# Layer statistics moved ahead of two stage boundaries, half of a normalisation moved to ScalarE, and the last attention output shared by two engines

## The chip, the cores and the metric

The program runs on the 8 cores of one Trainium2 chip, four cores on each of two dies. Every core works on its own part and exchanges nothing with the others. Each core has five engines with queues of their own: TensorE (PE, with its weight loads as PEld), VectorE (DVE), ScalarE (ACT), GpSimd (POOL) and SyncE (SP). The metric is the device time of the slowest core in microseconds (us); lower is better.

## What is computed

Four sequences of 1024 tokens with 128 features pass a feed-forward mixture ("ffn"), a causal attention with 16 heads, and the same ffn again, each behind a layer norm and each added back to x. The reference, cut:

```python
x = x + 0.5 * ffn(layernorm(x), Wc, bc, W1, b1, W2, b2)
x = x + attention(layernorm(x), gamma, w_q, w_kv, null_kv, q_scale, k_scale, w_out)
x = x + 0.5 * ffn(layernorm(x), Wc, bc, W1, b1, W2, b2)

def layernorm(x):            # over the 128 features
    m = mean(x); v = mean((x - m) ** 2)
    return (x - m) / sqrt(v + 1e-5)

def ffn(z):                  # groups of 32 tokens, 32 experts x 4 sets
    logits = einsum('bntd,des->bntes', z, Wc) + bc + tie
    perm = logits == max(logits over t)
    inner = relu(einsum over perm, W1 + b1)
    return einsum over (W2 inner + b2), perm

def attention(xn):           # two learned "null" keys and values per head
    q, k, v = xn @ w_q, split(xn @ w_kv);  q, k = l2norm(q) * q_scale, l2norm(k) * k_scale
    a = softmax(8 * q k^T - slope * distance, causal)
    return concat_heads(a v) @ w_out
```

## The kernel before

A sequence belongs to two cores. Each holds all 1024 tokens of it as 8 tiles of 128 tokens (tile t is `x[:, t, :]`, tokens on partitions), runs the first ffn on all 8, and then attention and the second ffn on its own 4 tiles only. Heads are worked in 8 pairs.

The three stages are three `nc.Block`s. A block ends with a barrier: each engine of the next block starts only when every engine has finished its instructions of the block before. Within a block each engine has its own instruction list, written out by hand for ffn and by four step tables for attention; semaphores tie the lists together.

*First seam (ffn to attention).* VectorE adds the last two halves of the ffn's result to x (L380). Behind the barrier it takes the statistics of all 8 tiles (`tile_stats`: 8 BN_STATS at L70, a wait for itself, 8 BN_AGGR at L74), the variance (L1008), an inverse root of eight short steps (L42 to L49), and normalises 8 tiles into `zn` (L1013, a view of the buffer `a_prob`), releasing TensorE after tiles 0 to 3 and again after tiles 4 to 7. TensorE meanwhile turns the null keys (L791, L792), multiplies them by the query weights (L795), and issues `keep_clock`: ten products of the identity with itself that nobody reads (L82, two records each). Then it transposes `zn` (L801). ScalarE copies null values (L891) and `null_wh` (L894), then turns the transposed tokens into `xh` (L898); VectorE makes `xl` (L1020). The first projection (L763) needs both halves of both.

*Second seam (attention to the second ffn).* For the last head pair TensorE's order is: attention times values for slots 0, 1 and 3 (L735), a transposition of the null probabilities (L810), slot 2 (L735), the product of the null values (L816), and the output product (L744: slots 0 to 3, for each the two heads of the pair, into two PSUM banks). L744 waits for ScalarE's copy of the values (`oT`, L843). VectorE copies the transposed null probabilities (L1024), adds the null product to x (L950), and then adds each slot's two heads, scaled by 1/sum: eight instructions (L957). Behind the barrier the second ffn has VectorE's statistics of 4 tiles (L70, L74), the inverse root, and the normalisation (L335), while TensorE issues 19 such identity products (L82) before it transposes (L201).

Of the kernel before, what the change touches and what calls it, by code (L numbers as in the profile page):

```python
# [17 lines left out]
ALU = mybir.AluOpType  # L18
ACT = mybir.ActivationFunctionType
AX = mybir.AxisListType  # L20
P = 128
# [63 lines left out]
def ffn(nc, x, tiles, ident, tie, weights, loaded, pre, opening=None):  # L85
# [10 lines left out]
    PARTS = 2  # L96
# [11 lines left out]
    with ExitStack() as ctx:  # L108
# [7 lines left out]
        bn = sb("bn", [P, tiles, 6])  # L116
# [43 lines left out]
        y_full = sem("y_full")  # L160

# [163 lines left out]
        def _(dve):  # L325
# [3 lines left out]
            tile_stats(nc, dve, step, x, tiles, bn, mv)  # L329
# [44 lines left out]
            for i in range(1, tiles, 2):  # L374
                dve.wait_ge(rt_full, i + 1)
                nc.vector.tensor_copy(Rt[:, i, :, :], ps[i % 4][:, :].rearrange("p (g d) -> p g d", g=PER)).then_inc(rt_by[1], 1)  # L376
            for q in range(PARTS):

                dve.wait_ge(y_full, q + 1)
                nc.vector.scalar_tensor_tensor(x[:, part(q), :], ps[4 + q][:, 0:SIZE * P].rearrange("p (t d) -> p t d", t=SIZE), 0.5, x[:, part(q), :], ALU.mult, ALU.add)  # L380
# [36 lines left out]
def attention(nc, x, ident, small, wh, wl, dist, shared):  # L417
# [11 lines left out]
    with ExitStack() as ctx:  # L429
# [47 lines left out]
        bn = sb("bn", [P, NK, 6])  # L477
        mv = sb("mv", [P, NK, 2])
        var = sb("var", [P, NK])
        rstd = sb("rstd", [P, NK])  # L480
        tmp = sb("tmp", [P, NK])
        tmp2 = sb("tmp2", [P, NK])

# [6 lines left out]
        zn_ready = sem("zn_ready")  # L490
# [105 lines left out]
        last_banks = [4, 1]  # L596

# [60 lines left out]
        def _(pe):  # L658
# [35 lines left out]
            def run(s, pair):  # L694
# [24 lines left out]
                if s[0] == "PV":  # L719
# [13 lines left out]
                    for j in range(keys):  # L733
                        for h in range(2):
# [4 lines left out]
                if s[0] == "Y":  # L739
                    pe.wait_ge(o_copied, pair + 1)  # L740
                    both = [fill_bank(s, pair, h) for h in range(2)]
                    for t in range(SLOTS):
# [33 lines left out]

            def null_part():
# [20 lines left out]
            for q in range(NK // 4):  # L798
                pe.wait_ge(zn_ready, q + 1)
# [4 lines left out]
            last_values = [s for s, pair in turns(pe_steps) if s[0] == "PV" and pair == HP - 1][-1]  # L804
            for s, pair in turns(pe_steps):
                if (s, pair) == (last_values, HP - 1):
                    pe.wait_ge(null_scaled, HP)
                    k = last_banks[0]
                    pe.wait_ge(freed[k], fill_count[k])
                    nc.tensor.transpose(ring[k][:, 0:P], null_all[:, :, :], ident[:, :]).then_inc(null_turned, 1)  # L810
                run(s, pair)
                if (s, pair) == (last_values, HP - 1):
# [3 lines left out]
                    nc.tensor.matmul(ring[k][:, :], nullT[:, :], nvo[:, :, :], start=True, stop=True).then_inc(null_out, 1)  # L816

        @block.scalar
        def _(act):
# [72 lines left out]
            ins.then_inc(nvb_ready, 1)  # L892
            act.wait_ge(null_w_full, 1)
            nc.scalar.copy(null_wh[:, :], ring[idle][:, 0:2 * NULL * HP]).then_inc(null_wh_ready, 1)  # L894
            for q in range(2):
                act.wait_ge(zT_full, q + 1)

                nc.scalar.activation(in_key_order(xh, q), by_slot(ring[turning[q]]), ACT.Copy, scale=gcol[:, 0:1]).then_inc(high_made, 1)  # L898

            act_first = [s for s, pair in turns(act_steps) if s[0] in ("QOc", "QXc") and pair == 0]  # L900
            for s, pair in turns(act_steps):
                run(s, pair)
                if (s, pair) == (act_first[-1], 0):
# [4 lines left out]
                    ins.then_inc(nvo_ready, 1)  # L908

        @block.vector  # L910
        def _(dve):
            def run(s, pair):
# [28 lines left out]
                if s[0] == "Yd":  # L941
                    h = s[1]
                    k, bank = bank_of(("Y",), h)
                    if h == 0:
# [3 lines left out]
                        if pair == HP - 1:  # L948
                            dve.wait_ge(null_out, 1)
# [309 lines left out]
```

## Time and profile before

| | us |
|---|---|
| median of 3 runs | 278.23 (277.83 to 279.46) |
| the profiled execution | 277.42 |
| its span, slowest core (core 6) | 275.7 |
| spans of the 8 cores | 272.4 to 275.7 |
| TensorE / VectorE / ScalarE / GpSimd busy on core 6 | 238.2 / 195.5 / 163.5 / 102.8 |

A busy engine in these views is one that has an instruction in flight. A timeline row is a group of like instructions: start, time from the first start to the last end, engine, line, operation, what it writes and reads, and in brackets how long the engine was idle ahead of it and what ended that. A row of stretches gives busy time per engine and, third from the right, the granted TensorE clock as a share of 2.4 GHz (0.50 is 1.2 GHz). Matmul ends are modelled, so a group's last end lies up to 0.3 us behind the start of the next.

### The profile page before, as it was taken

What the parts mean: (1) busy time and instruction counts of PE and PEld (TensorE: products, weight loads), DVE (VectorE), ACT (ScalarE), POOL (GpSimd) and SP (SyncE); (2) the same over time, 40 slices, a digit from 0 to 9 for tenths busy, and PEclk for the clock granted to TensorE, in tenths of its full rate; (3) what the DMA queues carried; (4) which work ended last, traced back from release to release, by engine and by line L of the source; (5) the groups of instructions that cost most, each with busy time, mean ns of one, the idle gap of its engine ahead of it and who ended that gap; (6) DMA issues with size and microseconds to landing.
All of it is one profiled execution on the core that took longest, in us unless ns stands there. A gap on an engine that the chain in (4) does not pass through costs nothing. (4 is left out here: it accounts for less than half of the span.)

```text
span 275.7 us, 7281 instructions; the slowest of 8 cores (272.4 to 275.7 us)
## 1 busy us (share of the span) xinstructions
PE 238.2 (86%) x2727; PEld 209.9 (76%) x2727; DVE 195.5 (71%) x528; ACT 163.5 (59%) x414; POOL 102.8 (37%) x266
## 2 busy tenths in 40 slices
PE   6487468988966999999999999999999979687693
PEld 6456367588855888988988988889889869476682
DVE  1759328575759778989899799799798783566253
ACT  7115482343363885958959959859679664233601
POOL 7051627310073745547537437456462000130000
PEclk9959959968976899999999999999999999999799
DMA  4798910000000000000000000000000000000001
GB/s 94 163 295 291 335 37 0 2 1 2 0 0 1 0 2 2 1 4 4 0 2 2 0 2 2 1 5 0 2 0 4 2 0 2 0 2 1 6 0 42
DMA packets 4100, 9.05 MB, mean 33 GB/s; under 512 B 1504, under 2 KB 3296, under 8 KB 3680
## 3 DMA queue, kind: packets, MB, share of 16 engines
q1 hardware_dynamic: 4064, 8.58, 10.6%
q8 instruction: 22, 0.36, 0.6%
q14 instruction: 14, 0.11, 0.1%
HBM read 8.31 MB, written 0.26 MB: 31 GB/s over the span
## 5 line engine op out<-in xcount | busy, mean ns | idle before, releaser
L834 ACT ACTIVATE a_prob<-a_prob,a_neg_max 128x1024 f32<-128x1024 f32 (+3 forms) x64 | 52.7, 826 | 26.8 <-DVE a_neg_max L934 26.8
L934 DVE CUSTOM_DVE_ANT_0 a_prob<-a_ring,dist,a_null_min 128x512 f32<-128x512 f32 (+1 forms) x64 | 44.6, 736 | 6.5 <-PE a_ring L709 6.4
L717 PE MATMUL a_ring<-ident,a_prob 128*128 128x128 f32 x320 | 41.1, 276 | 1.6 <-DVE a_probT L920 1.6
L717 PEld LDWEIGHTS a_ring<-ident,a_prob 128*128 128x128 f32 x320 | 35.7, 142 | 5.5 <-issue 3.2
L735 PE MATMUL a_outT<-a_probT,a_v 128*64 128x128 f32 x640 | 36.9, 274 | 0.0
L735 PEld LDWEIGHTS a_outT<-a_probT,a_v 128*64 128x64 f32 x640 | 34.7, 137 | 2.8 <-issue 2.7
L827 ACT COPY a_probT<-a_ring 128x512 f32<-128x512 f32 (+1 forms) x56 | 26.3, 564 | 8.0 <-PE a_ring L717 8.0
L600 POOL TENSOR_TENSOR a_unit<-a_vectors,a_rnorm 128x512 f32<-128x512 f32 x22 | 22.4, 1046 | 20.0 <-DVEq L992 18.8
L624 POOL TENSOR_TENSOR a_square<-a_vectors 128x512 f32<-128x512 f32 x21 | 21.9, 1042 | 17.5 <-ACT a_vectors L855 15.0
L763 PE MATMUL a_ring<-wh,a_xh 128*128 128x256 f32 (+2 forms) x72 | 25.2, 350 | 1.2 <-DVE a_xl L1020 1.2
L920 DVE COPY a_probT<-a_ring 128x512 f32<-128x512 f32 (+1 forms) x40 | 21.8, 578 | 5.8 <-PE a_ring L717 5.8
L705 PE MATMUL a_ring<-a_kh,a_qh 64*128 64x512 f32 (+1 forms) x96 | 20.7, 424 | 3.3 <-DVE a_kl L1003 1.8
L765 PE MATMUL a_ring<-wh,a_xl 128*128 128x256 f32 (+2 forms) x72 | 22.2, 308 | 0.0
L764 PE MATMUL a_ring<-wl,a_xh 128*128 128x256 f32 (+2 forms) x72 | 22.0, 305 | 0.0
L82 PEld LDWEIGHTS f_ps<-ident 128*128 128x128 f32 x116 | 15.9, 221 | 6.3 <-issue 3.9
L934 DVE CUSTOM_DVE_ANT_0 a_prob<-a_ring,dist,a_half_min 128x512 f32<-128x512 f32 (+1 forms) x32 | 20.4, 675 | 0.3 <-PE a_ring L709 0.3
L82 PE MATMUL f_ps<-ident 128*128 128x128 f32 x116 | 16.1, 305 | 5.0 <-PEq L429 2.7
L1003 DVE SCALAR_TENSOR_TENSOR a_kl<-a_ring,key_scale,a_kh 128x512 fp32r<-128x512 f32 x16 | 12.0, 751 | 9.0 <-ACT a_kh L878 9.0
L957 DVE SCALAR_TENSOR_TENSOR x<-a_ring,a_rtotal,x 128x128 f32<-128x128 f32 x64 | 17.9, 344 | 0.4 <-PE a_ring L744 0.4
L237 PE MATMUL f_ps<-f_hb,w 128*128 128x128 f32 x128 | 18.0, 312 | 0.0
L707 PE MATMUL a_ring<-a_kl,a_qh 64*128 64x512 f32 (+1 forms) x96 | 18.0, 367 | 0.0
L709 PE MATMUL a_ring<-a_kh,a_ql 64*128 64x512 f32 (+1 forms) x96 | 17.9, 364 | 0.0
(171 smaller groups left out, 489.5 us busy)
## 6 DMA issues: line engine op xcount, KB each, us to landing
w<-in_W SPq DMA_DIRECT2D x2, 2048.0 KB, 13.5
w_all<-in_w_qkv SPq DMA_DIRECT2D x1, 1728.0 KB, 22.1
x<-in_x SPq DMA_DIRECT2D x1, 512.0 KB, 5.2
wo<-in_w_out SPq DMA_DIRECT2D x1, 512.0 KB, 18.2
dist<-in_dist SPq DMA_DIRECT2D x1, 512.0 KB, 22.6
wqT<-in_w_qT SPq DMA_DIRECT2D x1, 512.0 KB, 23.5
out_x<-x SPq DMA_DIRECT2D x1, 256.0 KB, 2.8
wc<-in_Wc SPq DMA_DIRECT2D x1, 64.0 KB, 4.0
```

The source lines that it names most:

```text
L82: nc.tensor.matmul(out, ident[:, :], ident[:, :], start=True, stop=True)
L600: ops.tensor_tensor(unit[:, g, :, :, :], vectors[:, g, :, :, :], rnorm[:, g, :, :].unsqueeze(3).to_broadcast([P, 4, 2, DH]), ALU.mult).the ...
L624: nc.gpsimd.tensor_tensor(square[:, g, :, :, :], part, part, ALU.mult).then_inc(squared[g], 1)
L717: ins = nc.tensor.transpose(bank[:, P * (j % 4):P * (j % 4) + P], prob[t][:, h, P * j:P * j + P], ident[:, :])
L735: ins = nc.tensor.matmul(outT[own[h], P * t:P * t + P], v[r][:, j, own[h]], probT[t][:, h, P * j:P * j + P], start=(j == 0), stop=(j == ke ...
L763: nc.tensor.matmul(out, xh[:, c], high, start=True, stop=False)
L764: nc.tensor.matmul(out, xh[:, c], low, start=False, stop=False)
L765: ins = nc.tensor.matmul(out, xl[:, c], high, start=False, stop=True)
L827: nc.scalar.copy(probT[t][:, h, c:e], bank[:, 0:e - c]).then_inc(freed[k], 1)
L834: nc.scalar.activation(p, p, ACT.Exp, bias=neg_max[a][:, t, h:h + 1], scale=-1.0, accum_out=row_sum[a][:, t, h:h + 1]).then_inc(exp_done[t ...
L920: nc.vector.tensor_copy(probT[t][:, h, c:e], bank[:, 0:e - c]).then_inc(freed[k], 1)
L934: nc.vector.tensor_tensor_reduce(out=prob[t][:, h, first:end], in0=bank[:, 0:end - first], in1=dist[:, N - wide(t) + first:N - wide(t) + e ...
```

## The change

It touches three things.

1. `tile_stats` is split. BN_STATS of x now stand at the end of the stage that produces x, on VectorE, ahead of the block's barrier; the next stage only aggregates. For the first seam these are 8 instructions behind both L380 additions; for the second, 4 instructions between and behind the last additions of attention. The very first layer norm is as it was.
2. Tiles 4 to 7 of attention's `zn` are made by ScalarE in two passes (subtract the mean, then scale), tiles 0 to 3 by VectorE as before. VectorE makes the negated means (`nm`) in one instruction more.
3. For the last head pair the null transposition moves into the middle of slot 3, the null product ahead of slot 2, and the output product is split: slots 0 and 1 fill the two old banks, slots 2 and 3 two more. VectorE scales and adds head 0, ScalarE scales head 1 into `scaled`, and VectorE adds that two slots at a time.

```diff
-def tile_stats(nc, dve, step, x, tiles, bn, mv):
-    for t in range(tiles):
-        ins = nc.vector.bn_stats(bn[:, t, :], x[:, t, :])
-    ins.then_inc(step, 1)
-    dve.wait_ge(step, 1).then_inc(step, -1)
+def aggregate(nc, dve, step, tiles, bn, mv):
     for t in range(tiles):
         ins = nc.vector.bn_aggr(mv[:, t, :], bn[:, t, :])
...
 # end of the ffn, VectorE
+            def statistics(dve, q):
+                dve.wait_ge(x_added, q + 1)
+                for t in range(SIZE * q, SIZE * q + SIZE):
+                    nc.vector.bn_stats(bn_next[:, t, :], x[:, t, :])
             for q in range(PARTS):
                 dve.wait_ge(y_full, q + 1)
-                nc.vector.scalar_tensor_tensor(x[:, part(q), :], ...)
+                nc.vector.scalar_tensor_tensor(x[:, part(q), :], ...).then_inc(x_added, 1)
+                if bn_next is not None and q:
+                    statistics(dve, q - 1)
+            if bn_next is not None:
+                statistics(dve, PARTS - 1)
...
 # attention, TensorE
                     for j in range(keys):
+                        if (s, pair) == (last_values[-2], HP - 1) and j == keys // 2:
+                            null_turn()
...
+            def last_product(both):
+                for h in range(2):
+                    k = more_banks[h]
+                    pe.wait_ge(freed[k], fill_count[k])
+                for t in range(SLOTS):
+                    for h in range(2):
+                        bank = both[h][1] if t < 2 else ring[more_banks[h]]
+                        ins = nc.tensor.matmul(bank[:, P * t:P * t + P], oT[own[h], ...], wo[own[h], HP - 1, :], start=True, stop=True)
...
 # attention, ScalarE
+            act.wait_ge(nm_ready, 1)
+            for t in range(NK // 2, NK):
+                ins = nc.scalar.activation(zn[:, t, :], x[:, t, :], ACT.Identity, bias=nm[:, ...])
+            ins.then_inc(zn_centred, 1)
             act.wait_ge(null_w_full, 1)
             nc.scalar.copy(null_wh[:, :], ...)
+            act.wait_ge(zn_centred, 1)
+            act.wait_ge(rstd_ready, 1)
+            for t in range(NK // 2, NK):
+                ins = nc.scalar.activation(zn[:, t, :], zn[:, t, :], ACT.Copy, scale=rstd[:, t:t + 1])
+            ins.then_inc(zn_ready[1], 1)
...
+            def scale_last_head(act):      # at the end: wait for the bank, 2 x ACT.Copy with scale, twice
...
 # attention, VectorE, last pair
+                for u in range(2):
+                    ...                    # wait for slots 2u, 2u+1
+                    for t in range(2 * u, 2 * u + 2):
+                        ins = nc.vector.scalar_tensor_tensor(x[:, t, :], (bank, more)[u][...], rtotal[...], x[:, t, :], ALU.mult, ALU.add)
+                    ins.then_inc(h_added, 1)
+                    if u:
+                        statistics(dve, 0)
+                    dve.wait_ge(h_added, u + 1)
+                    dve.wait_ge(h_scaled, u + 1)
+                    nc.vector.tensor_tensor(x[:, two, :], x[:, two, :], scaled[:, two, :], ALU.add).then_inc(x_added, 1)
+                statistics(dve, 1)
```

VectorE at the first seam, before (`f_` is the first ffn, `a_` attention; the two branches are the block boundary):

```order
L376 COPY f_Rt<-f_ps 128x512 x4
L380 SCALAR_TENSOR_TENSOR x<-f_ps,x 128x512 x2
L108 UNCONDITIONAL_BRANCH
L910 UNCONDITIONAL_BRANCH
L70 BN_STATS a_bn<-x 128x6 x8
L74 BN_AGGR a_mv<-a_bn 128x2 x8
L1008 TENSOR_SCALAR a_var<-a_mv 128x8
```

And now:

```order
L380 COPY f_Rt<-f_ps 128x512 x4
L391 SCALAR_TENSOR_TENSOR x<-f_ps,x 128x512 x2
L386 BN_STATS bn_a<-x 128x6 x8
L104 UNCONDITIONAL_BRANCH
L978 UNCONDITIONAL_BRANCH
L70 BN_AGGR a_mv<-bn_a 128x2 x8
L1106 TENSOR_SCALAR a_var<-a_mv 128x8
L1107 TENSOR_SCALAR a_nm<-a_mv 128x4
```

All eight BN_STATS have moved from behind the block boundary to ahead of it, behind both additions.

TensorE at the end of attention, before (`a_outT` is the bank of the values, L82 the identity products of the second ffn):

```order
L735 MATMUL a_outT<-a_probT,a_v 64x128 x28
L810 MATMUL a_ring<-ident,a_null_all 128x128
L735 MATMUL a_outT<-a_probT,a_v 64x128 x12
L816 MATMUL a_ring<-a_nvo,a_nullT 128x512
L744 MATMUL a_ring<-wo,a_oT 128x128 x8
L429 UNCONDITIONAL_BRANCH
L191 UNCONDITIONAL_BRANCH
L82 MATMUL f_ps<-ident 128x128 x19
```

And now:

```order
L761 MATMUL a_outT<-a_probT,a_v 64x128 x20
L854 MATMUL a_ring<-ident,a_null_all 128x128
L761 MATMUL a_outT<-a_probT,a_v 64x128 x8
L861 MATMUL a_ring<-a_nvo,a_nullT 128x512
L761 MATMUL a_outT<-a_probT,a_v 64x128 x12
L814 MATMUL a_ring<-wo,a_oT 128x128 x8
L444 UNCONDITIONAL_BRANCH
L190 UNCONDITIONAL_BRANCH
L78 MATMUL f_ps<-ident 128x128 x19
```

The null product (L816, now L861) has moved from behind the last values product to ahead of it; the output product now follows the values directly.

VectorE at the end of attention, now (before, these were one L950, eight L957 and, behind the boundary, four L70):

```order
L1078 TENSOR_TENSOR x<-x,a_ring 128x512
L1090 SCALAR_TENSOR_TENSOR x<-a_ring,a_rtotal,x 128x128 x2
L1096 TENSOR_TENSOR x<-x,a_scaled 128x256
L1090 SCALAR_TENSOR_TENSOR x<-a_ring,a_rtotal,x 128x128 x2
L1103 BN_STATS bn<-x 128x6 x2
L1096 TENSOR_TENSOR x<-x,a_scaled 128x256
L1103 BN_STATS bn<-x 128x6 x2
L444 UNCONDITIONAL_BRANCH
L323 UNCONDITIONAL_BRANCH
L70 BN_AGGR f_mv<-bn 128x2 x4
```

Four scaled additions, two plain additions and four BN_STATS now stand ahead of the boundary where eight scaled additions stood.

## Rows read from the trace of the kernel before

**Rows 1.** The page's first line: span of the slowest core.

```profile
span 275.7 us, 7281 instructions; the slowest of 8 cores (272.4 to 275.7 us)
```

**Rows 2.** Timeline of core 6, first seam: start, us, engine, line, operation, [idle before].

```profile
54.18 1.32 DVE L380 SCALAR_TENSOR_TENSOR x<-f_ps,x 128x512 f32<-128x512 f32 x2
...
55.80 1.65 DVE L70 BATCH_NORM_STATS2 a_bn<-x 128x6 f32<-128x128 f32 x8 [0.30 <-PEq L108]
55.80 0.24 PE L791 MATMUL a_outT<-ident,nkn 64*128 64x64 f32 x1 [1.06 <-PEq L108]
...
56.55 2.72 PE L795 MATMUL a_ring<-a_null_keys,wqT 128*128 128x4 f32 x16 [0.44 <-ACT a_null_keys L884]
...
57.60 0.64 DVE L74 BATCH_NORM_AGGREGATE a_mv<-a_bn 128x2 f32<-128x6 f32 x8
...
59.12 4.61 PE L82 MATMUL a_ring<-ident 128*128 128x128 f32 x20
...
59.60 0.19 ACT L894 CAST a_null_wh<-a_ring 128x32 fp32r<-128x32 f32 x1
...
61.23 2.14 DVE L1013 TENSOR_SCALAR a_prob<-x,a_mv,a_rstd 128x128 f32<-128x128 f32 x8
...
63.53 1.44 PE L801 MATMUL a_ring<-ident,a_prob 128*128 128x128 f32 x8
...
66.85 0.30 PE L763 MATMUL a_ring<-wh,a_xh 128*128 128x128 f32 x1 [1.21 <-DVE a_xl L1020]
```

**Rows 3.** Timeline of core 0, the same seam.

```profile
54.77 1.32 DVE L380 SCALAR_TENSOR_TENSOR x<-f_ps,x 128x512 f32<-128x512 f32 x2
...
64.01 0.66 PE L801 MATMUL a_ring<-ident,a_prob 128*128 128x128 f32 x4 [0.37 <-DVE a_prob L1013]
...
66.32 0.30 PE L763 MATMUL a_ring<-wh,a_xh 128*128 128x128 f32 x1 [0.98 <-DVE a_xl L1020]
```

**Rows 4.** Stretches of core 6; the granted clock stands third from the right.

```profile
57.00:58.00 1.00, 1.00 (x9) 1.00 (x9) 0.85 (x9) 0.94 (x6) 0.00 (x0) 0.76 0.02 8
...
64.00:65.00 1.00, 1.00 (x9) 1.00 (x8) 0.00 (x0) 0.43 (x1) 0.00 (x0) 0.83 0.00 0
```

**Rows 5.** Stretches of core 0.

```profile
59.00:60.00 1.00, 1.00 (x6) 1.00 (x6) 0.56 (x4) 0.93 (x7) 0.00 (x0) 0.51 0.00 0
...
62.00:63.00 1.00, 1.00 (x9) 0.88 (x7) 1.00 (x5) 0.00 (x0) 0.00 (x0) 0.78 0.00 0
```

**Rows 6.** Timeline of core 6, second seam.

```profile
230.21 3.28 PE L735 MATMUL a_outT<-a_probT,a_v 128*64 128x128 f32 x56
...
232.38 0.22 POOL L655 TENSOR_TENSOR a_null_all<-a_null_prob,a_rtotal 128x16 f32<-128x16 f32 x1 [0.32 <-DVE a_rtotal L940]
...
235.14 1.13 PE L816 MATMUL a_ring<-a_nvo,a_nullT 128*128 128x512 f32 x2
235.26 0.59 ACT L843 COPY a_oT<-a_outT 128x512 f32<-128x512 f32 x1 [3.85 <-PE a_outT L735]
...
236.19 1.16 PE L744 MATMUL a_ring<-wo,a_oT 64*128 64x128 f32 x16
...
237.46 2.29 DVE L957 SCALAR_TENSOR_TENSOR x<-a_ring,a_rtotal,x 128x128 f32<-128x128 f32 x8 [0.37 <-PE a_ring L744]
...
240.07 4.48 PE L82 MATMUL f_ps<-ident 128*128 128x128 f32 x38 [2.71 <-PEq L429]
...
241.09 0.38 DVE L74 BATCH_NORM_AGGREGATE f_mv<-f_bn 128x2 f32<-128x6 f32 x4
...
245.30 0.95 PE L201 MATMUL f_ps<-ident,f_z 128*128 128x128 f32 x4 [0.75 <-DVE f_z L335]
```

**Rows 7.** Timeline of core 5, second seam, the same identity products.

```profile
238.71 6.11 PE L82 MATMUL f_ps<-ident 128*128 128x128 f32 x38 [2.71 <-PEq L429]
```

**Rows 8.** Timeline of core 6 behind the first seam: prices of like instructions.

```profile
70.22 0.43 DVE L974 TENSOR_TENSOR a_square<-a_vectors 128x256 f32<-128x256 f32 x1 [0.19 <-ACT a_vectors L869]
...
73.06 1.15 ACT L907 ACTIVATE a_nvo<-a_outT,blk 128x128 f32<-128x128 f32 x4
```

More of the change, by code:

```diff
@@ L82, in keep_clock, with ffn @@
         nc.tensor.matmul(out, ident[:, :], ident[:, :], start=True, stop=True)
-def ffn(nc, x, tiles, ident, tie, weights, loaded, pre, opening=None):
+def ffn(nc, x, tiles, ident, tie, weights, loaded, pre, opening=None, bn=None, bn_next=None):
     wc, bcol, w1, b1, w2, b2 = weights
@@ L115, in ffn @@
         permT = sb("permT", [P, tiles, P])
-        bn = sb("bn", [P, tiles, 6])
+        measured = bn is not None
+        if not measured:
+            bn = sb("bn", [P, tiles, 6])
         mv = sb("mv", [P, tiles, 2])
@@ L327, in _ @@
                 opening["vector"](dve)
-            tile_stats(nc, dve, step, x, tiles, bn, mv)
+            if not measured:
+                for t in range(tiles):
+                    ins = nc.vector.bn_stats(bn[:, t, :], x[:, t, :])
+                ins.then_inc(step, 1)
+                dve.wait_ge(step, 1).then_inc(step, -1)
+            aggregate(nc, dve, step, tiles, bn, mv)
             nc.vector.tensor_scalar(var[:, :], mv[:, :, 1], EPS, None, ALU.add).then_inc(step, 1)
@@ L596, in attention @@
         last_banks = [4, 1]
+        more_banks = [k for k in range(RING) if k not in last_banks and k not in banks['Y',]][:2]
         def normalise(ops, g):
@@ L775, in run @@
                     ins.then_inc(full[k], 1)
+            def last_product(both):
[5 more added lines that the diff above has]
+                        bank = both[h][1] if t < 2 else ring[more_banks[h]]
+                        ins = nc.tensor.matmul(bank[:, P * t:P * t + P], oT[own[h], P * t:P * t + P], wo[own[h], HP - 1, :], start=True, stop=True)
+                        if t == 1:
+                            ins.then_inc(full[both[h][0]], 1)
+                        if t == 3:
+                            ins.then_inc(more_full, 1)
             def null_part():
@@ L1008, in _, with statistics @@
+            def statistics(dve, u):
+                dve.wait_ge(x_added, u + 1)
+                for t in range(2 * u, 2 * u + 2):
+                    nc.vector.bn_stats(bn_next[:, t, :], x[:, t, :])
+            aggregate(nc, dve, step, NK, bn, mv)
             nc.vector.tensor_scalar(var[:, :], mv[:, :, 1], 1.0 + EPS, EPS * EPS, ALU.mult, ALU.add).then_inc(step, 1)
+            nc.vector.tensor_scalar(nm[:, :], mv[:, NK // 2:NK, 0], -1.0, None, ALU.mult).then_inc(nm_ready, 1)
             dve.wait_ge(step, 1).then_inc(step, -1)
@@ L1015, in _ @@
+            ins.then_inc(zn_ready[0], 1)
             dve.wait_ge(null_wh_ready, 1)
```

92 lines of the change are left out of this document (64 added, 28 removed).

## Prediction

> **What bounds the kernel now.** The span is 275.7 us [rows 1] against 277.42 for the whole execution, so 1.7 lie around it; the change can only move the span. I looked at the spans and clocks of the cores first, then at the timeline of each seam on the slowest core, then at the same seam on the other cores, then at the granted clock there. The chain of waits on the page reaches back into the last stage only and says nothing of the seams.
>
> *First seam.* VectorE's last additions end at 54.18 + 1.32 = 55.50. All engines start the next stage at 55.80: VectorE 0.30 after its own last instruction, TensorE after an idle 1.06 put down to the boundary [rows 2]. So the boundary waits for VectorE, and whatever VectorE does ahead of it holds up everyone. Behind it two chains run. VectorE: statistics 1.65, aggregation at 57.60, inverse root, normalisation from 61.23 at 2.14 / 8 = 0.27 a tile, so tiles 0 to 3 are done at 62.30 and all eight at 63.37. TensorE: null keys, L795, then ten identity products that read nothing of x, from 59.12 for 4.61; only then, at 63.53, the transposes, with no wait noted ahead of them [rows 2]. On the slowest core the tokens are thus ready 1.2 us before TensorE comes to them: **TensorE's own list ends last, not the statistics**. Its clock was granted in full up to about 57.5, at half (1.2 GHz) until about 64.3, while it had been idle or on tiny products ahead of that [rows 4]. On core 0 the half-rate stretch is shorter, about 59.0 to 62.4 [rows 5]; there the two chains tie, TensorE waiting 0.37 for tiles 4 to 7 [rows 3]. From the first L380 to the first projection it is 12.67 on core 6 [rows 2] and 11.55 on core 0 [rows 3]; cores 5 and 7 are like core 6, 1 to 4 like core 0.
>
> *Second seam.* TensorE: values of slots 0, 1, 3 from 230.21, slot 2, the null product at 235.14, the output product at 236.19. ScalarE's copy of the values runs at 235.26 for 0.59, beside the null product, so that product costs the path only some 0.3 (235.85 to 236.19). VectorE starts 1.27 after the output product began, works 2.29, and the boundary opens at 240.07, 3.88 after the output product's start. Behind it TensorE's identity products take 4.48 (to 244.55) and the transposes wait another 0.75 for VectorE until 245.30 [rows 6].
>
> **The change, first seam (term A).** Eight BN_STATS go from behind the boundary to ahead of it. They cannot hide in VectorE's wait for the second addition: they stand behind both additions in its list. So the boundary opens 8 x 0.206 = 1.65 later, at 57.45, for TensorE, ScalarE, GpSimd and VectorE alike [rows 2]. VectorE itself is where it was: its aggregation starts at 57.45 instead of 57.60, 0.15 won since it need not wait for its own statistics, less up to 0.1 for the added negated means. TensorE's list behind the boundary is unchanged and all of it moves by 1.65: transposes at 63.53 + 1.65 = 65.18. Nothing hides that; what hid the statistics before was exactly these idle-time products.
>
> Half of the normalisation on ScalarE: its null copies end at 59.60, now 61.25; four centrings at 1.15 / 4 = 0.29 [rows 8] reach 62.4, `null_wh` 62.6, four scalings 63.8, with two waits for itself of up to 0.15 some 64.1. TensorE comes to tiles 4 to 7 after its first four transposes, near 65.9. The handover costs nothing while TensorE is that late, and wins nothing; if that cover goes, ScalarE is the last (rival 1). By the Trainium skill (ScalarE: Activation LUTs, Rules for kernel authors) additions and multiplications belong on VectorE, not ScalarE; rows agree, since ScalarE's two passes over four tiles take 2.3 where VectorE's one takes 1.07, and by that rule (all eight tiles on VectorE, done near 63.3) the sum would be the same on core 6, where neither is late, and rival 1 would come out 0.8 earlier.
>
> So A = +1.65 on a core whose clock behaves as on core 6. Bounds: TensorE is idle or on tiny products 1.65 longer, so more cores may get core 6's pattern; a core of core 0's kind that falls into it pays 12.67 - 11.55 + 1.65 = +2.77. A core of core 6's kind that gets core 0's pattern pays 11.55 + 1.65 - 0.37 - 12.67 = +0.2. I take +1.65, the row of the slowest core.
>
> **Second seam (term B).** Four steps.
> (1) The null transposition moves to the middle of slot 3. Forty of the 56 records of the values product [rows 6] end near 230.21 + 40/56 x 3.0 = 232.35; the null probabilities are ready at 232.60 [rows 6]. TensorE, which did not wait before, stands about 0.3.
> (2) The null product (235.14 to 236.19, 1.05) goes ahead of slot 2. VectorE's addition of it was hidden before (0.37 of wait ahead of L957 [rows 6]), so bringing it forward wins nothing, but it no longer lies beside ScalarE's copy: slot 2 ends 1.3 later, the copy at 237.2, the output product at about 237.2 instead of 236.19: +1.0. Bounds +0.75 (no stall in step 1) to +1.1.
> (3) From the output product to the boundary. VectorE may start after half of it, near 0.8 instead of 1.27. It then has four scaled additions (2.29 / 2 = 1.14), two plain ones at 0.43 [rows 8], four BN_STATS at 0.206 [rows 2], and up to two waits for its own writes at 0.15: 3.1 to 3.2. ScalarE's two scalings of 0.29 run beside VectorE's two. With 0.32 to the boundary that is 4.2 instead of 3.88: +0.3 (0 to +0.4). VectorE gave four scaled additions away (1.14) and took back 0.86 + 0.82.
> (4) Behind the boundary VectorE aggregates at once: its statistics and wait, 241.09 - 240.07 = 1.0, are gone. The boundary opens 1.0 + 0.3 = 1.3 later, at 241.4, so VectorE is +0.3 in all. But TensorE's 4.48 of identity products start at 241.4 and end at 245.85, after VectorE's tokens (245.30 + 0.3): the products become the last here too, +0.55 for the transposes; the short wait VectorE still causes inside the group goes, some 0.1.
> B = +0.5. Low end 0 (boundary only +0.75 later). High end +1.3: on core 5 these products ran longer, 6.11, and already ended last [rows 7], so it pays the whole delay of the boundary.
>
> **Sum.** 1.65 + 0.5 = +2.15 on the profiled 277.42 gives 279.57; the median of the runs is 0.81 above the profiled one, so **280.4**. Ends: +0.2 + 0 gives 278.4, +2.77 + 1.3 gives 282.3. What changes under 0.5% (1.39 us) a measurement of this kernel can hardly tell from none.
>
> **Rivals.**
> *Rival 1, not slower: TensorE keeps its full clock at the first seam.* Then L795, 2.57 on core 6 with the part from 57.5 on at half clock, takes about 0.95 + 1.62 / 2 = 1.8, and the products about 4.61 / 2 = 2.3 [rows 2, 4]; from a boundary at 57.45, with L795 0.75 behind it, they end near 62.3. Now ScalarE's tiles at 64.1 are the last, and with 66.32 - 64.01 = 2.31 from the last four transposes to the projection [rows 3] that is 66.4 on core 6: -0.45, or +0.7 against a core of core 0's kind. With B it gives 278.3 to 279.4. It decides from the point where TensorE reaches tile 4 before 64.1. For it: the clock does differ from core to core. Against: all eight cores fell to half clock there with an idle stretch 1.65 shorter. Chance 0.12.
> *Rival 2: the second seam does what it was cut for.* If the moved null steps fill time in which TensorE would have stood anyway, the output product is not later, the boundary is +0.3, the products end at 244.85 and VectorE's tokens come near 244.6: B = -0.4, in all 279.5. Against: the timeline shows no wait of TensorE ahead of the null product [rows 6]. Chance 0.12.
> *Rival 3: half clock for longer.* +2.77 and +1.3 on the same core: 282.3. The extra idle time speaks for it, that only cores 2 and 5 ran the second products slowly [rows 7] against it. Chance 0.11. The Trainium skill (TensorE: Matmul & The Clock Gate, What's actually happening) says that the slow clock is the default and activity releases it, at moments not tied to the kernel's start; that cores 0 and 6 differ agrees, and by it this rival is open in any run.
>
> **How the numbers follow.** The forecast has 0.65, rivals 0.12, 0.12 and 0.11. The forecast and rival 3 lie above +0.5%, but for some 0.03 of the forecast's low end; rivals 1 and 2 lie within it, but for 0.03 where clock and second seam both go well: faster 0.03, same 0.24, slower 0.73. The range leaves out the lowest part of rival 1 and the top of rival 3: 278.6 to 282.0.
>
> **What would show it.** Right: the boundary 1.95 after L391's last addition ends; aggregation straight behind it; the identity products ending after VectorE's tiles on nearly all cores; 13 to 14.5 us from the first L391 to the first projection; the copy of the values starting about 6.35 after the values product of slot 0, where it was 235.26 - 230.21 = 5.05; no wait for VectorE ahead of the second ffn's first transpose. Wrong: if TensorE starts the next stage while VectorE still has BN_STATS to do, if the products end well before the normalised tiles, or if the output product starts no later than before.

## The result, and the profile after

The changed kernel takes 284.01 us (median of 5 runs, 280.79 to 285.40), the kernel before, on the same chip, 278.47 (5 runs). The ratio is 1.0171 with a 95% interval of 1.0129 to 1.0214: **slower by 1.7%**, 4.8 us. The sign was forecast with 0.73; the time, 280.4 with a range of 278.6 to 282.0, was not: the median lies 2 us above the range. The ratios here leave out slow executions (of these, the run of 285.40, over 1.5% above the fastest); the two medians are 5.5 us apart. A later repetition (`e5_again`) gave 283.27 and 1.0186 (1.0140 to 1.0232).

The profiled execution is the fastest of the five, 280.79. The first view shows the span and the granted clock of each core:

```profile
core 0: 278.5 us, clock 0.944
core 1: 279.0 us, clock 0.926
...
core 6: 279.1 us, clock 0.932
core 7: 276.8 us, clock 0.945
```

Before it was 272.4 to 275.7 us. Every core takes longer here, not only the slowest. Next the timeline of core 6 at the first seam, answering to [rows 2]:

```profile
55.67 1.32 DVE L391 SCALAR_TENSOR_TENSOR x<-f_ps,x 128x512 f32<-128x512 f32 x2
...
56.91 1.63 DVE L386 BATCH_NORM_STATS2 bn_a<-x 128x6 f32<-128x128 f32 x8
...
58.84 0.64 DVE L70 BATCH_NORM_AGGREGATE a_mv<-bn_a 128x2 f32<-128x6 f32 x8 [0.30 <-PEq L104]
58.84 0.24 PE L834 MATMUL a_outT<-ident,nkn 64*128 64x64 f32 x1 [2.61 <-PEq L104]
...
59.59 3.06 PE L838 MATMUL a_ring<-a_null_keys,wqT 128*128 128x4 f32 x16 [0.44 <-ACT a_null_keys L930]
...
62.51 4.62 PE L78 MATMUL a_ring<-ident 128*128 128x128 f32 x20
62.60 1.11 DVE L1112 TENSOR_SCALAR a_prob<-x,a_mv,a_rstd 128x128 f32<-128x128 f32 x4 [0.24 <-DVEq L39]
...
64.02 1.28 ACT L948 ACTIVATE a_prob<-a_prob,a_rstd 128x128 f32<-128x128 f32 x4
...
66.92 1.09 PE L844 MATMUL a_ring<-ident,a_prob 128*128 128x128 f32 x8
...
69.88 0.30 PE L792 MATMUL a_ring<-wh,a_xh 128*128 128x128 f32 x1 [1.21 <-DVE a_xl L1119]
```

The statistics hold the boundary up as worked out: TensorE is idle for 2.61 ahead of it where it was 1.06. The tokens are ready at 63.71 (VectorE) and 65.30 (ScalarE), but TensorE's identity products occupy it until 66.9. From the first L391 to the first projection it is 14.21; it was 12.67 on this core.

What I had not taken for granted is the other cores. Stretches of core 0, the core on which the half clock was short before [rows 5]:

```profile
60.00:61.00 1.00, 1.00 (x6) 1.00 (x6) 0.51 (x4) 0.93 (x7) 0.00 (x0) 0.50 0.03 8
...
65.00:66.00 1.00, 1.00 (x6) 1.00 (x6) 0.00 (x0) 0.04 (x1) 0.00 (x0) 0.50 0.00 0
```

The granted clock is 0.50 in both stretches: on this core the half clock lasts from 59.4 to 66.2 and covers most of the identity products (62.72 to 66.87). On core 0 the same distance went from 11.55 to 14.21, +2.66. Six of the eight cores show 14.14 to 14.22, one 13.97, one 15.27.

The second seam on core 6, answering to [rows 6]:

```profile
233.75 2.40 PE L761 MATMUL a_outT<-a_probT,a_v 128*64 128x128 f32 x40
...
236.19 0.14 PEld L854 LDWEIGHTS a_ring<-ident,a_null_all 128*128 128x128 f32 x1 [0.27 <-POOL a_null_all L679]
236.19 0.33 PE L854 MATMUL a_ring<-ident,a_null_all 128*128 128x128 f32 x1
...
237.47 1.13 PE L861 MATMUL a_ring<-a_nvo,a_nullT 128*128 128x512 f32 x2
...
240.11 0.59 ACT L889 COPY a_oT<-a_outT 128x512 f32<-128x512 f32 x1 [5.16 <-PE a_outT L761]
240.75 1.16 PE L814 MATMUL a_ring<-wo,a_oT 64*128 64x128 f32 x16 [0.68 <-ACT a_oT L889]
...
244.81 0.38 DVE L70 BATCH_NORM_AGGREGATE f_mv<-bn 128x2 f32<-128x6 f32 x4 [0.31 <-PEq L444]
244.81 5.96 PE L78 MATMUL f_ps<-ident 128*128 128x128 f32 x38 [2.90 <-PEq L444]
244.91 1.80 POOL L182 MEMSET f_hb<- 128x2048 f32 x1
...
245.34 1.40 DVE L334 TENSOR_SCALAR f_var<-f_mv 128x4 f32<-128x4 f32 x1
...
249.38 1.11 DVE L339 TENSOR_SCALAR f_z<-x,f_mv,f_rstd 128x128 f32<-128x128 f32 x4 [0.15 <-DVEq L39]
...
250.61 0.60 PE L200 MATMUL f_ps<-ident,f_z 128*128 128x128 f32 x4
```

TensorE now stands 0.68 for ScalarE's copy, and the output product begins 7.00 behind the values product (240.75 less 233.75) instead of 5.98. Two things are new behind the boundary. The identity products take 5.96 where they took 4.48, with the granted clock at half:

```profile
245.00:246.00 1.00, 1.00 (x5) 1.00 (x6) 0.85 (x4) 0.93 (x1) 1.00 (x1) 0.50 0.02 8
246.00:247.00 1.00, 1.00 (x7) 1.00 (x6) 0.85 (x2) 1.00 (x2) 0.72 (x1) 0.50 0.00 0
```

It is so on all eight cores (5.96 to 6.11); before only cores 2 and 5 had it. And VectorE's variance, `f_var`, takes 1.40 for four numbers a partition and ends with GpSimd's memset of `hb` (246.74 and 246.71). From the aggregation to the normalisation VectorE now takes 4.57 where it took 3.56, so the 1.0 that it gained by having its statistics behind it is gone again.

The same distances as means over the eight cores of one execution each, in us. First seam: first addition to the first projection; second seam: last pair's values product to the second ffn's logits; middle and last stage: what lies between and behind.

| | first seam | middle | second seam | last stage |
|---|---|---|---|---|
| before | 11.97 | 162.72 | 16.15 | 28.89 |
| after | 14.30 | 162.88 | 17.82 | 27.90 |
| difference | +2.33 | +0.16 | +1.67 | -0.99 |

One us comes back in the last stage: before, six cores had a half-clock stretch from about 257 on; after, one has.

These are +3.2 in the mean core. The table leaves out what lies ahead of the first seam. There the execution after is another 0.9 longer (first addition at 55.20 in the mean, before at 54.31), though the change has nothing in that stage; in the traces of the twelve other runs it is 54.65 to 55.39, so this is the draw of one execution and not the change.

The time rose by 4.8, and what the mean core does not explain is spread between the cores. In `e5_again` the mean span of the cores was 278.40 against 274.87 before (+3.53; 5 and 18 executions); the slowest core's 281.84 against 276.78 (+5.06): the slowest stood 1.9 above the mean before and 3.4 after.

### The profile page after: what moved, and what is told of

Read it like the earlier page. It is cut to its first block and busy times, and to the rows that moved or that the text cites. A ratio compares the mean times of both kernels' runs of the same rounds, so it can differ in the third digit from the quotient of the medians.

```text
span 279.1 us, 7291 instructions; the slowest of 8 cores (276.7 to 279.1 us)
## 1 busy us (share of the span) xinstructions
PE 239.5 (86%) x2727; PEld 211.3 (76%) x2727; DVE 195.5 (70%) x523; ACT 167.2 (60%) x426; POOL 102.7 (37%) x266
## 5 line engine op out<-in xcount | busy, mean ns | idle before, releaser
L78 PEld LDWEIGHTS f_ps<-ident 128*128 128x128 f32 x116 | 16.6, 229 | 6.5 <-issue 4.1
L78 PE MATMUL f_ps<-ident 128*128 128x128 f32 x116 | 16.8, 313 | 5.2 <-PEq L444 2.9
L236 PEld LDWEIGHTS f_ps<-f_hb,w 128*128 128x128 f32 x128 | 17.1, 220 | 0.1
```

What stands on the lines that cost most here:

```text
L78: nc.tensor.matmul(out, ident[:, :], ident[:, :], start=True, stop=True)
L236: ins = nc.tensor.matmul(r_bank(j)[:, P * k:P * k + P], w2[:, e, :], h, start=True, stop=True)
```

## The experiments

The theory after the result: the products that keep TensorE's clock end last at both seams, and a later boundary costs its delay plus what the half clock adds. The rival: moved work itself (statistics, ScalarE's half, the null steps) ends last. Seam lengths below are means over the eight cores of the profiled execution.

### One part at a time

**The first seam's statistics alone**, on the kernel before:

```diff
@@ ffn, VectorE, behind both additions to x
+for q in range(PARTS):
+    dve.wait_ge(x_added, q + 1)
+    for t in range(SIZE * q, SIZE * q + SIZE):
+        nc.vector.bn_stats(bn_next[:, t, :], x[:, t, :])
@@ attention, VectorE
-tile_stats(nc, dve, step, x, NK, bn, mv)
+for t in range(NK):
+    ins = nc.vector.bn_aggr(mv[:, t, :], bn[:, t, :])
+ins.then_inc(step, 1)
```

> The kernel before with one part of the change: the eight statistics of the first seam ahead of the boundary, nothing else. Theory (the boundary opens 1.65 us later, TensorE's own list and its half-rate stretch move and grow with it): first addition to first projection about 14.2 us on nearly all cores (before: 11.55 or 12.67), the second seam as before, in all +1.5 to +2.5 us. Rival (ScalarE's half of the normalisation is what costs at the first seam): this kernel has none of it, so 12.7 us or less and no change in the time.

Measured: 281.42 (280.52 to 283.12), ratio 1.0106 (1.0065 to 1.0147). First seam 14.11, second 16.32. The statistics alone make the first seam what it is in the whole change (14.30). The second seam is not edited here; four cores had its identity products at half clock in this execution, where two had before.

**ScalarE's half alone**, on the kernel before:

```diff
@@ attention, VectorE
-for q in range(NK // 4):
-    for t in range(4 * q, 4 * q + 4):
+nc.vector.tensor_scalar(nm[:, :], mv[:, NK // 2:NK, 0], -1.0, None, ALU.mult).then_inc(nm_ready, 1)
...
+for t in range(NK // 2):
@@ attention, ScalarE
+for t in range(NK // 2, NK):
+    ins = nc.scalar.activation(zn[:, t, :], x[:, t, :], ACT.Identity, bias=nm[:, t - NK // 2:t - NK // 2 + 1])
...
+for t in range(NK // 2, NK):
+    ins = nc.scalar.activation(zn[:, t, :], zn[:, t, :], ACT.Copy, scale=rstd[:, t:t + 1])
```

> The kernel before with another part alone: tiles 4 to 7 normalised by ScalarE in two passes, the statistics behind the boundary as before. Theory: no loss; 12.66 us from first addition to first projection on cores whose identity products run at half clock, about 11.2 instead of 11.55 on the others; in all 0 to -0.4 us. Rival (the handover to ScalarE costs): tiles 4 to 7 come last, the first projection 0.5 to 1 us later than before.

Measured: 278.75, ratio 0.9997 (0.9971 to 1.0023). The first seam was 11.28 on three cores, 12.45 on one and 12.67 on four: a core with the short half-clock stretch gains 0.27 (11.55 before), where VectorE's last tiles ended last; the others gain nothing.

**The second seam alone** (the changed kernel with the first seam as before):

```diff
-ffn(nc, x, TILES, ident, tie, weights, (choice_loaded, experts_loaded), "f1_", opening, bn_next=bn_a)
+ffn(nc, x, TILES, ident, tie, weights, (choice_loaded, experts_loaded), "f1_", opening)
@@ attention, VectorE
+for t in range(NK):
+    ins = nc.vector.bn_stats(bn[:, t, :], x[:, t, :])
+ins.then_inc(step, 1)
+dve.wait_ge(step, 1).then_inc(step, -1)
@@ attention, ScalarE
-for t in range(NK // 2, NK):
-    ins = nc.scalar.activation(zn[:, t, :], x[:, t, :], ACT.Identity, bias=nm[:, t - NK // 2:t - NK // 2 + 1])
...
```

> The kernel before with the second seam's part alone (null steps moved, last output shared with ScalarE, the four statistics ahead of the boundary); the first seam as before. Theory: the output product 7.0 us behind the start of the last pair's values product (before 6.0), the boundary 11.1 behind it (before 9.9), the second ffn's identity products at half clock on most cores, its logits 17.7 behind (before 16.0): +1.0 to +1.7 us in all. Rival (only the first seam costs): within 0.5 us of before.

Measured: 279.13, ratio 1.0009 (0.9989 to 1.0030). Its second seam is 17.83 on every core, as in the whole change, and its last stage 27.74, no core with the stretch at 257: 1.68 lost, 1.15 given back. In the mean span of the cores the three parts have +2.53, -0.30 (ScalarE's half) and +0.88, together 3.11, within 0.5 of the change's +3.53. In the slowest core they have +2.92, -0.09 and +0.28, together 3.11, against +5.06 (five executions of the change, on another chip). **The parts come near the whole in the mean core and not in the slowest.** In the repetition's profiled execution the slowest core (span 282.8, clock 0.915) had a first seam of 14.22, a middle of 164.88, a second seam of 18.83 and a last stage of 28.96, so it was late in the last three (163.17, 18.04 and 28.00 in that execution's mean). Why one core collects so much is not shown.

**The change again**, without an edit, beside the next kernel on one chip:

> The changed kernel once more, beside the others of this group. What is asked is its time: the profiled execution of it was 280.8, three other runs of it 284. By the sums of the seams (first seam +2.3 on the mean core, second +1.7, of which about 1.0 comes back in the last stage) it should stand 3 us above the kernel before, near 282; if the seams hurt each other further on, near 284.

Measured: 283.27, ratio 1.0186 (1.0140 to 1.0232), nearer the second expectation. The mean core has what the seams add up to, and the slowest core has more (above).

**The null steps in their old order**, the rest of the change kept:

```diff
@@ attention, TensorE, last pair, in the middle of slot 3's values
-if (s, pair) == (last_values[-2], HP - 1) and j == keys // 2:
-    null_turn()
@@ ahead of and behind slot 2's values
+null_turn()
+run(s, pair)
 pe.wait_ge(nullT_ready, 1)
...
 nc.tensor.matmul(ring[k][:, :], nullT[:, :], nvo[:, :, :], start=True, stop=True).then_inc(null_out, 1)
-run(s, pair)
```

> The changed kernel with TensorE's null steps of the last pair in the old order (transposition ahead of slot 2, null product behind it, beside ScalarE's copy); all else as changed. Theory (the null product lost its cover): the output product 6.0 us behind the start of the values product instead of 7.0, the boundary 10.0 instead of 11.1, the logits 16.0 to 16.9 instead of 17.8: 1 us below the changed kernel on each core. Rival (the order is free, the lateness comes from the shared output and the statistics): 7.0 stays, no change.

Measured: 281.75, ratio 1.0126 (1.0101 to 1.0151). The output product is back at 5.98 behind the values product; the boundary opens 10.07 behind it instead of 11.06 and the second seam is 16.63. The moved null steps cost 1.0 at the boundary. The statistics and the shared output together cost the other 0.2 (9.86 before).

### The clock itself

**Identity products ahead of both boundaries**, so that TensorE does not stand idle there, the change kept whole:

```diff
@@ ffn, TensorE, last instruction of the first ffn
+keep_clock(nc, ident, ps[7][:, 0:P], 10)
@@ attention, TensorE, last instruction
+keep_clock(nc, ident, ring[6][:, 0:P], 11)
```

> The changed kernel plus identity products that nobody reads at the end of TensorE's list of the stage before each boundary (10 ahead of the first, 11 ahead of the second), in time in which it was idle; the boundaries open as late as in the changed kernel. If the loss is the clock falling while TensorE idles: no half-rate stretch at the seams, 11.9 to 12.9 us at the first (14.2 in the changed kernel), logits 16.5 behind the values product at the second (17.7), in all 3 to 4 us below the changed kernel. If the loss is the lateness of the boundary alone: 13.2 to 14.2 and 17.2 to 17.7, under 1.5 us below it.

Measured: 279.50, ratio 1.0031 (1.0005 to 1.0056). Core 6 at both seams:

```profile
61.66 2.48 PE L78 MATMUL a_ring<-ident 128*128 128x128 f32 x20
64.04 0.66 PE L846 MATMUL a_ring<-ident,a_prob 128*128 128x128 f32 x4
65.60 0.66 PE L846 MATMUL a_ring<-ident,a_prob 128*128 128x128 f32 x4 [0.91 <-ACT a_prob L952]
...
241.58 4.48 PE L78 MATMUL f_ps<-ident 128*128 128x128 f32 x38 [0.30 <-PEq L446]
241.68 1.81 POOL L182 MEMSET f_hb<- 128x2048 f32 x1
242.11 1.41 DVE L336 TENSOR_SCALAR f_var<-f_mv 128x4 f32<-128x4 f32 x1
...
246.81 0.44 PE L200 MATMUL f_ps<-ident,f_z 128*128 128x128 f32 x2 [0.75 <-DVE f_z L341]
```

Nothing was taken away, the first boundary is even later than in the change (3.29 behind the first addition instead of 3.18), and the ratio falls from 1.0171 to 1.0031, some 3.9 of the 4.8 us. The ten products at the first seam take 2.48 instead of 4.62, and the seam is 12.23 in the mean: most of the first seam's loss was clock. Two cores kept a half-clock stretch there (12.6 and 12.7); the other six have 12.1. On core 6, behind full-clock products ScalarE's tiles end last there (TensorE waits 0.91), which is the situation of rival 1. At the second seam no core is at half clock, and VectorE ends last (0.75), although its statistics are gone from behind the boundary: its variance takes 1.41 beside the memset. So the seam is 17.23, where 16.5 was expected.

**The same on the kernel before:**

```diff
@@ ffn, TensorE, last instruction of the first ffn
+keep_clock(nc, ident, ps[7][:, 0:P], 3)
@@ attention, TensorE, last instruction
+keep_clock(nc, ident, ring[6][:, 0:P], 10)
```

> The kernel before plus identity products at the end of TensorE's lists (3 ahead of the first boundary, 10 ahead of the second). If TensorE's clock at the seams is what splits the cores: 11.55 from first addition to first projection on all cores, logits at 16.0 on all, in all 0.5 to 1 us below the kernel before. If the clock does not matter there: no change.

Measured: 278.65, ratio 0.9999 (0.9975 to 1.0023). The second seam is 16.00 on all cores, none at half clock; the first is still 12.76 on four cores and 11.65 on four, and all eight have a half-clock stretch there. The expected gain of 0.5 to 1 us did not come. Three products ahead of the first boundary did not keep the clock up through the idle time and the four-column products behind it; the ten of the fill kernel did so on six cores.

### Towards a faster kernel

**First attempt:** what had paid so far. First-seam statistics behind the boundary, ScalarE's half, the shared output with its four statistics ahead, the null steps in the old order, products ahead of the boundaries:

```diff
@@ on the changed kernel with the null steps in their old order; first seam's statistics
-ffn(nc, x, TILES, ident, tie, weights, (choice_loaded, experts_loaded), "f1_", opening, bn_next=bn_a)
+ffn(nc, x, TILES, ident, tie, weights, (choice_loaded, experts_loaded), "f1_", opening)
...
@@ TensorE: ahead of the boundaries, and behind the second
+keep_clock(nc, ident, ps[7][:, 0:P], 3)
...
+keep_clock(nc, ident, ring[6][:, 0:P], 11)
...
-keep_clock(nc, ident, ps[7][:, 0:P], 15 + tiles)
+keep_clock(nc, ident, ps[7][:, 0:P], 15 + tiles if opening else 14)
```

> A kernel put together from the parts: statistics of the first seam behind the boundary as before, ScalarE's half as changed, null steps in the old order, last output shared and its four statistics ahead of the boundary as changed, identity products ahead of both boundaries (3 and 11), and 14 instead of 19 behind the second. Theory: 11.3 at the first seam on all cores (before 11.55 or 12.67), boundary 10.1, logits 15.2 at the second (before 16.0 to 16.6): 1 to 2 us below the kernel before. If one of the parts costs by itself (shared output, ScalarE's half): not below it.

Measured: 280.14, ratio 1.0066 (1.0032 to 1.0100): slower. The first seam was 12.05 (11.38 on four cores, about 12.7 on four). Behind the second boundary, on core 6:

```profile
238.51 3.36 PE L78 MATMUL f_ps<-ident 128*128 128x128 f32 x28 [0.30 <-PEq L446]
238.61 1.81 POOL L182 MEMSET f_hb<- 128x2048 f32 x1
239.03 1.41 DVE L336 TENSOR_SCALAR f_var<-f_mv 128x4 f32<-128x4 f32 x1
...
243.73 0.96 PE L200 MATMUL f_ps<-ident,f_z 128*128 128x128 f32 x4 [1.86 <-DVE f_z L341]
```

TensorE waits 1.86 for VectorE, the second seam is 16.25, and all eight cores show the half-clock stretch in the last stage (29.64).

**The memset alone**, on the kernel with 10 and 11 products:

```diff
@@ second ffn, GpSimd
-nc.gpsimd.memset(hb[:, :, :, :], 0.0).then_inc(hb_zeroed, 1)
 for q in range(PARTS):
     pool.wait_ge(z_high, q + 1)
...
+nc.gpsimd.memset(hb[:, :, :, :], 0.0).then_inc(hb_zeroed, 1)
```

> Fill kernel (the changed kernel with 10 and 11 identity products ahead of the boundaries), and in the second ffn GpSimd's memset of hb moved behind its two subtractions for zl. In the fill kernel the output product to the second ffn's transpositions is bound by VectorE, 5.23 us behind the boundary, with f_var's tensor_scalar 1.40 us long where it is 0.2 to 0.4 elsewhere, ending when the memset ends. Theory (the memset holds up VectorE's small operation): f_var takes 0.2 to 0.4 us, aggregation to normalisation falls from 4.57 to about 3.6 us, the transpositions come 16.33 -> 15.6 us behind the start of the last pair's values product (TensorE's own list of products then ends last), logits 17.23 -> 16.5, time 279.5 -> 278.8. Rival (the operation is long by itself, or waits for something else behind the boundary): no row moves, 279.5.

Measured: 279.29, ratio 1.0020 (0.9994 to 1.0047). Core 6:

```profile
242.91 0.38 DVE L70 BATCH_NORM_AGGREGATE f_mv<-bn 128x2 f32<-128x6 f32 x4 [0.35 <-PEq L449]
...
243.44 0.17 DVE L339 TENSOR_SCALAR f_var<-f_mv 128x4 f32<-128x4 f32 x1
...
246.26 1.12 DVE L344 TENSOR_SCALAR f_z<-x,f_mv,f_rstd 128x128 f32<-128x128 f32 x4 [0.15 <-DVEq L39]
```

`f_var` fell from 1.41 to 0.17 and aggregation to normalisation from 4.58 to 3.35; the second seam went from 17.23 to 16.26. The mechanism is as the theory has it, but the time cannot be told from the fill kernel's: the last stage went from 28.07 to 28.93, with the half-clock stretch at 256 to 260 on six cores where the fill kernel had it on two.

**Second attempt:** the first one with the memset late, 17 products behind the second boundary, and the first seam's products spread among its small ones:

```diff
@@ attention, TensorE
+keep_clock(nc, ident, ring[spare][:, 0:P], 2)
 pe.wait_ge(null_keys_ready, 1)
 for m in range(HP):
+    keep_clock(nc, ident, ring[spare][:, 0:P], 1)
     ins = nc.tensor.matmul(ring[idle][:, 4 * m:4 * m + 4], wqT[:, m, :], null_keys[:, m, :], start=True, stop=True)
...
-keep_clock(nc, ident, ring[spare][:, 0:P], 10)
+keep_clock(nc, ident, ring[spare][:, 0:P], 5)
...
-keep_clock(nc, ident, ring[spare][:, 0:P], 3)
+keep_clock(nc, ident, ring[spare][:, 0:P], 6)
```

> Meant to beat both kernels: the earlier attempt (statistics of the first seam behind the boundary, normalising halved with ScalarE, last output shared, null steps in their old order, 4 statistics ahead of the second boundary, 3 and 11 identity products ahead of the boundaries) with the memset of hb late, 17 instead of 14 products behind the second boundary, and the first seam's products spread: 2 ahead of the null keys' products, one ahead of each of the eight, 5 behind them, 6 behind the transpositions. Theory (the earlier attempt lost to the memset and to TensorE standing idle): first seam 11.4 us on all cores instead of 11.4 or 12.7, second seam's logits at 15.3 instead of 16.25, last stage at 28 instead of 29.6; the whole 1 to 2 us under the kernel before, 276.5 to 278. Rival (the half-clock stretches only move to other places): 278 to 280, with the stretches after the seams longer.

Measured: **276.41** (274.75 to 276.62), ratio 0.9896 (0.9863 to 0.9928): 1% faster than the kernel before. The first seam is 11.38 on all eight cores, the second 15.00 on all eight; the last stage 28.09. Core 6:

```profile
61.55 1.36 PE L78 MATMUL a_ring<-ident 128*128 128x128 f32 x10
62.72 1.11 DVE L1125 TENSOR_SCALAR a_prob<-x,a_mv,a_rstd 128x128 f32<-128x128 f32 x4 [0.24 <-DVEq L39]
...
63.89 1.09 PE L849 MATMUL a_ring<-ident,a_prob 128*128 128x128 f32 x8 [0.98 <-DVE a_prob L1125]
...
240.61 4.03 PE L78 MATMUL f_ps<-ident 128*128 128x128 f32 x34 [0.30 <-PEq L449]
```

TensorE waits for VectorE's tokens at the first seam now (0.98), so its products no longer end last there. The fill kernel, with the statistics ahead of the boundary, had 12.1 on its six full-clock cores: keeping the clock up did not make the early statistics pay at this seam, though the identity products differ between the two as well.

**The spread products and the late memset on the kernel before**, with nothing of the change (3 and 10 products ahead of the boundaries; in attention the counts of the kernel above):

```diff
+keep_clock(nc, ident, ps[7][:, 0:P], 3)
...
+    keep_clock(nc, ident, ring[spare][:, 0:P], 1)
...
+keep_clock(nc, ident, ring[6][:, 0:P], 10)
...
+nc.gpsimd.memset(hb[:, :, :, :], 0.0).then_inc(hb_zeroed, 1)
```

> The kernel before with 3 and 10 products ahead of the boundaries, its first seam's products spread in the same way (2, then one ahead of each of eight, 5, 6), and the memset of hb late in the second ffn. Theory: first seam 11.7 us on all cores (12.76 on four of them with the lumped products), second seam 16.0 (TensorE's products end last there, so the memset does not show), 278.0. Rival (the clock of the first seam does not depend on how the products lie): 278.6 as with the lumped ones.

Measured: 277.18, ratio 0.9937 (0.9911 to 0.9963). The first seam is 11.65 on all eight cores, at full clock, where the 16 lumped products left four at 12.76: the number and place of the products decide it. The second seam is 15.79, a little under the 16.0 expected, as the variance no longer waits (0.17). Between 0.4 and 0.6 of the best version's gain needs none of the change: 0.6 by the ratios, 0.4 by the mean span of the cores (1.01 of 2.42).

**The memset put back** in the best version:

```diff
@@ second ffn, GpSimd
+nc.gpsimd.memset(hb[:, :, :, :], 0.0).then_inc(hb_zeroed, 1)
 for q in range(PARTS):
     pool.wait_ge(z_high, q + 1)
...
-nc.gpsimd.memset(hb[:, :, :, :], 0.0).then_inc(hb_zeroed, 1)
```

> The best version with one thing put back: GpSimd's memset of hb ahead of its zl subtractions, as in the changed kernel. It tells what the memset is worth in the whole time. Theory (it holds up VectorE's variance by 1.2 us, and VectorE is last behind the second boundary there): variance 1.40 instead of 0.17, transpositions 15.3 instead of 14.10, logits 16.2 instead of 15.00, first seam 11.4 as in the best version, time about 1 us above the best version's 276.41, 277.2 to 277.6. Rival (as with the fill kernel, the last stage gives it back): the rows move so, but the time stays at 276.2 to 276.7.

Measured: 277.23, ratio 0.9936 (0.9906 to 0.9966). `f_var` 1.40, transpositions 15.33, second seam 16.23 on every core. The mean span of the cores is 1.16 under the kernel before where the best version is 2.42 under it: here the memset costs its 1.2, since VectorE is last. The two intervals of the whole time still touch.

## Why the prediction missed

**What bounds the kernel: right.** TensorE's own list ends last at the first seam; products that read nothing of x take 4.61, and 2.48 once the clock holds. On cores 0 to 4 the two chains tied before; after the change TensorE's list is last on all eight.

**Term A, mechanism right, size off.** +1.65 was taken, from the slowest core's row; +2.33 in the mean was measured. On core 6 it was +1.54. The first failed step is "I take +1.65, the row of the slowest core": the five cores that had core 0's short pattern before fell into the long one. Four of them paid 2.6 to 2.7, near the text's high end of +2.77; core 1, at half clock from 56.8 to 67.0, paid 3.72, beyond it. With nearly all cores at 14.2, any of them can be the slowest, and pricing one core's row is not enough. Rival 1's tie with ScalarE is real (the fill kernel), but needs a clock that the changed kernel does not get.

**Term B.** Steps (1) and (2) came as forecast: ScalarE's copy starts 6.36 behind the values product (forecast 6.35, before 5.05), and the output product is 1.0 later. Of step (1)'s stall of 0.3 the row of weight loads (PEld) shows 0.27 ahead of the transposition, ended by the null probabilities; before, the gap there was 0.17 without such a wait. Step (3): the boundary 4.06 behind the output product, forecast 4.2; boundary in all +1.2, forecast 1.3. The second failed step is (4), and it failed twice. "4.48 of identity products" were 5.96 to 6.11 on all eight cores: I treated the slow products of [rows 7] as a property of two cores, though the boundary came later and TensorE stood longer ahead of it. And "VectorE is +0.3 in all" left out GpSimd's memset: the normalisation starts 15.63 behind the values product on core 6, where it was 14.44, so VectorE is +1.2. In the changed kernel the slow products cover this; with the products at full clock (fill kernel) the transpositions wait 0.75 for VectorE. B was +1.67 in the mean instead of +0.5.

**Not in the sum:** the last stage gives 1.0 back, with the half-clock stretch of that stage on one core instead of six.

**The sum.** 0.81 was put on the profiled time to come to the median. After, the median lies 3.2 above the profiled execution: the slowest of eight is a draw, and the draw became wider (1.9 above the mean core, then 3.4). By these means A came to 0.7 and B to 1.2 more than the sum, the spread to 1.5 more, and the last stage to 1.0 less: an estimate of some 2.5, with the middle's 0.16, of the 2.8 by which 1.0171 times 278.47 lies above 280.4.

**Rival 3**, half clock for longer, is what happened; it had 0.11, on the ground that only two cores ran the second products slowly. The longer idle time, which the text named for it, should have weighed more. The Trainium skill (TensorE: Matmul & The Clock Gate, What's actually happening) says that the slow clock is the default and activity releases it. The trace agrees at the first boundary: TensorE is idle there for 2.61 instead of 1.06 on every core, and the five cores with the short half-clock stretch all have the long one. At the second boundary it is idle for 2.90 instead of 2.71, and the slow products go from two cores to eight; but with that seam unedited they were also seen on four cores and on one (the first two experiments), so idle time alone does not settle it there.

Rival 2 falls: the null steps' new place costs 1.0 at the output product.

## What to carry to other kernels

Ahead of a boundary for all engines, work on one engine also makes TensorE stand idle, and what stands behind it can then run at half clock: price a moved instruction by its delay plus the half-clock time of what follows, on all cores. With several cores, forecast the mean core and the spread apart: here the parts came within 0.5 of the whole in the mean core, and the slowest core took 2 us more than its parts. Before moving work off an engine, see whose instruction it starts beside: the 1.0 won by moving four statistics went into waiting for a memset.

## What was not expected of the hardware

*A small VectorE operation waits for GpSimd's memset.* In the kernel before, with its memset ending at 241.97, the operation ended at 242.00, and so only 0.2 of it was waiting:

```profile
240.17 1.80 POOL L183 MEMSET f_hb<- 128x2048 f32 x1
...
241.62 0.38 DVE L330 TENSOR_SCALAR f_var<-f_mv 128x4 f32<-128x4 f32 x1
```

In the changed kernel it is 1.40; with the memset moved it is 0.17, and with the memset put back 1.40 again. The aggregation beside the memset's start is not stretched (0.38 in each). The Trainium skill (SBUF — State Buffer, SBUF: two separate sides) says that GpSimd and some kinds of VectorE operation share one pair of ports as an exclusive lock, which whichever starts first holds for its whole instruction. The trace agrees: the memset started first (244.91 and 245.34), and the ends coincide.

*A lump of products does not hold the clock on every core; spread ones did.* With 16 products in lumps (3, 10, 3) four cores of eight stayed at 12.76; 24 spread between the small ones left none below full clock (11.65, and 11.38 in the best version). Number and place were changed together, but 23 in lumps left two cores at 12.6 and 12.7 (the fill kernel) and three at 12.5 to 12.7 (the same with its memset late), where the others had 12.1.

*The clock at one seam may show at the next.* In the executions whose second seam ran at half clock on all eight cores, one core (the change), two (its repetition) and none (the second seam alone) had the later stretch, near 257; in those at full clock there on all cores it was two to eight cores. Single cores had both, so it is no rule. Why is open; no run was made that changes this alone.
